# Biases of a two-layer gradient sweep: added by VectorE in PSUM in place of TensorE matmuls

### What does this kernel compute?

```python
def _lmm(Ws, bs, x):
    for i in range(2):
        x = x + silu(x @ Ws[i] + bs[i])
    return x

x = _layernorm(h)                                   # 8 x 1500 tokens of 256
keys, queries, values = x @ Wk, x @ Wq, x @ Wv
alr = sigmoid(x @ Wlr + blr) * MAX_ALR
def loss_fn(params):
    preds = _lmm(*params, keys).reshape(-1, D)
    per_tok = mean((preds - values.reshape(-1, D)) ** 2, axis=-1)
    return sum(per_tok * alr.reshape(-1))
gWs, gbs = grad(loss_fn)((Ws, bs))
retrieved = _lmm(adamw_step(Ws, gWs), adamw_step(bs, gbs), queries)
h = h + retrieved
...                                                 # experts' feed-forward layers
```

### What was edited?

The bias matmuls of both layers leave the sweep. Ahead of the sweep one matmul spreads both biases over 125 rows into PSUM and VectorE copies them to `bias_rows`. In each step VectorE adds the row to the bank of each layer, in place and for both tiles at once, and ScalarE's activations wait for that addition instead of for the matmul. The first layer's addition is the first instruction of VectorE's step; the second layer's stands behind `shift`. On ScalarE the cast of the next pair's x_t now stands ahead of the second layer's Silu, and on VectorE its low part stands ahead of `diff`.

```diff
+        bias_rows = sb("bias_rows", [TOK, 2, 1, D])
...
 # ScalarE, step
                     if s.has(CUR):
                         k = s.slot(CUR, 2)
-                        act.wait_ge(z0_filled, s.n(CUR))
+                        act.wait_ge(zb0_ready, s.n(CUR))
...
+                    if s.has(NORM):
+                        act.wait_ge(xt_filled, s.n(NORM))
+                        if s.has(NORM + 2):
+
+                            act.wait_ge(v_filled, s.n(NORM + 2))
+                            act.wait_ge(x_stored[s.slot(NORM + 2, 2)], s.stores(NORM + 2))
+                        nc.scalar.copy(x_t[:, s.slot(NORM, 2), :, HI], turned(p_k)).then_inc(xth_ready, 1)
                     if s.has(CUR):
-                        act.wait_ge(z1_filled, s.n(CUR))
+                        act.wait_ge(zb1_ready, s.n(CUR))
                         if s.has(CUR + 1):
                             act.wait_ge(dz0_ready, s.n(CUR + 1))
                         nc.scalar.activation(pair(p_dx), pair(p_z1), ACT.Silu).then_inc(s1_ready, 1)
-                    if s.has(NORM):
-                        act.wait_ge(xt_filled, s.n(NORM))
-                        if s.has(NORM + 2):
-
-                            act.wait_ge(v_filled, s.n(NORM + 2))
-                            act.wait_ge(x_stored[s.slot(NORM + 2, 2)], s.stores(NORM + 2))
-                        nc.scalar.copy(x_t[:, s.slot(NORM, 2), :, HI], turned(p_k)).then_inc(xth_ready, 1)
...
 # VectorE
+                    dve.wait_ge(biases_filled, 1)
+                    nc.vector.tensor_copy(bias_rows[:, :, 0, :], pair(p_z1))
+
+                def add_bias(bank, l):
+                    return nc.vector.tensor_tensor(pair(bank), pair(bank),
+                                                   bias_rows[:, l].broadcast_to([TOK, 2, D]), ALU.add)
 
                 def step(s):
+                    if s.has(CUR):
+                        dve.wait_ge(z0_filled, s.n(CUR))
+                        add_bias(p_z0, 0).then_inc(zb0_ready, 1)
                     if s.has(TAP):
                         pool_rows(s)
...
                     if s.has(CUR):
+                        dve.wait_ge(z1_filled, s.n(CUR))
+                        add_bias(p_z1, 1).then_inc(zb1_ready, 1)
+                    if s.has(NORM):
+                        dve.wait_ge(xth_ready, s.n(NORM))
+                        low_turned(x_t[:, s.slot(NORM, 2)], p_k).then_inc(xt_ready, 1)
+                    if s.has(CUR):
                         dve.wait_ge(s1_ready, s.n(CUR))
...
                         nc.vector.tensor_tensor(diff[:, :, :], u[:, :, :], pair(p_dx), ALU.add).then_inc(diff_ready, 1)
-                    if s.has(NORM):
-                        dve.wait_ge(xth_ready, s.n(NORM))
-                        low_turned(x_t[:, s.slot(NORM, 2)], p_k).then_inc(xt_ready, 1)
...
 # TensorE
+                mm(p_z1[0:TOK, :], bias_on[:, :], bias[:, :, :].rearrange("p l d -> p (l d)"), start=True,
+                   stop=True).then_inc(biases_filled, 1)
...
-                def layer(dst, turned_in, w, l=None):
+                def layer(dst, turned_in, w):
 
                     for a in range(2):
                         out = dst[0:TOK, a * D:(a + 1) * D]
-                        last = product(out, lambda h, k: turned_in[:, a, h, k, :], lambda h, k: w[:, h, k, :],
-                                       stop=l is None)
-                        if l is not None:
-                            last = mm(out, bias_on[:, :], bias[:, l, :], start=False, stop=True, skip_group_check=True)
+                        last = product(out, lambda h, k: turned_in[:, a, h, k, :], lambda h, k: w[:, h, k, :])
                     return last
...
-                        layer(p_z0, xt, w_z, 0).then_inc(z0_filled, 1)
+                        layer(p_z0, xt, w_z).then_inc(z0_filled, 1)
...
-                        layer(p_z1, x1_t, w_1, 1).then_inc(z1_filled, 1)
+                        layer(p_z1, x1_t, w_1).then_inc(z1_filled, 1)
```

More of the change, by code:

```diff
@@ L237, in gradient_sweep @@
         setup_v = sem("setup_v")
+        biases_filled = sem("biases_filled")
+        zb0_ready = sem("zb0_ready")
+        zb1_ready = sem("zb1_ready")
         half_ready = sem("half_ready")
@@ L577, in step @@
                                              scale=rstd[:, k, 1:2], bias=shift[:, k, 1:2]).then_inc(xn_ready, 1)
-                    if s.has(CUR):
-                        act.wait_ge(z1_filled, s.n(CUR))
-                        if s.has(CUR + 1):
-                            act.wait_ge(dz0_ready, s.n(CUR + 1))
-                        nc.scalar.activation(pair(p_dx), pair(p_z1), ACT.Silu).then_inc(s1_ready, 1)
                     if s.has(NORM):
@@ L589, in step @@
                         nc.scalar.copy(x_t[:, s.slot(NORM, 2), :, HI], turned(p_k)).then_inc(xth_ready, 1)
+                    if s.has(CUR):
+                        act.wait_ge(zb1_ready, s.n(CUR))
+                        if s.has(CUR + 1):
+                            act.wait_ge(dz0_ready, s.n(CUR + 1))
+                        nc.scalar.activation(pair(p_dx), pair(p_z1), ACT.Silu).then_inc(s1_ready, 1)
                     if s.has(CUR):
```

### What does the profiler show before the change?

How to read it: one execution, slowest core, us unless ns; L and a number is a source line. 1 busy time by engine, 2 the same in 40 slices (tenths; PEclk the granted TensorE clock), 3 DMA queues, 4 the chain that set the end, 5 groups by cost and what they waited for, 6 DMA issues and landing times.

```text
span 2634.6 us, 45685 instructions
## 1 busy us (share of the span) xinstructions
PE 2525.8 (96%) x15540; PEld 2260.1 (86%) x15540; DVE 1620.8 (62%) x3318; ACT 1602.5 (61%) x2806; POOL 742.5 (28%) x843
## 2 busy tenths in 40 slices
PE   2999999999569999999999999999999999999998
PEld 2999999999458888888888888888888888888887
DVE  3777777776656656565565656556565665656554
ACT  2666666666346656666665666666666666666665
POOL 5888888885340011011001101001011001101100
PEclk9999999999779999999999999999999999999999
DMA  3232322221330021111012111011211012111000
GB/s 125 98 112 107 112 103 100 98 92 57 106 100 25 24 63 32 54 42 39 27 33 64 32 49 46 9 58 32 64 32 44 21 33 63 32 55 34 24 9 9
DMA packets 82029, 148.85 MB, mean 56 GB/s; under 512 B 5327, under 2 KB 74802, under 8 KB 79794
## 3 DMA queue, kind: packets, MB, share of 16 engines
q1 hardware_dynamic: 81794, 145.97, 17.1%
HBM read 72.22 MB, written 49.15 MB: 46 GB/s over the span
## 4 chain that ended last, share of the span: by engine, by line
PE 71%; POOL 1%; issue 0%; DVE 0%; DMA 0%; SPq 0%; ACT 0%; ACTq 0%; DVEq 0%; POOLq 0%
PE p L1407 61%; PE p_z L1407 7%; PE p_t L1413 2%; PE p_z L1460 1%; POOL ffn_w L1178 0%; DMA acc<-in_L_ffn_W_dram 0%; PE p_z L1474 0%; POOL rstd L1161 0%; POOL feat L1172 0%; SPq L1127 0%; POOL var_eps L1156 0%; SPq L1088 0%; DVE ffn_w L1390 0%; PE p_z L1470 0%; DVE xn L1356 0%
## 5 line engine op out<-in xcount | busy, mean ns | idle before, releaser
L1407 PEld LDWEIGHTS p<-ffn_w,h2s 128*125 128x125 f32 x4608 | 580.2, 186 | 26.7 <-issue 5.2
L1407 PE MATMUL p<-ffn_w,h2s 128*125 128x256 f32 x4608 | 600.6, 283 | 2.2 <-DVE h2s L1284 2.2
L1407 PE MATMUL p<-h1s,ffn_w 128*128 128x500 f32 x2304 | 566.1, 394 | 1.6 <-DVE h1s L1284 1.6
L1407 PE MATMUL p<-xt_use,ffn_w 128*128 128x500 f32 x2304 | 560.7, 392 | 0.0
L1284 DVE TENSOR_TENSOR h2s<-h2f,h2s 128x500 fp32r<-128x500 f32 x384 | 261.1, 680 | 416.3 <-ACT h2s L1198 414.7
L1193 ACT ACTIVATE h2f<-p,bn_shift,bn_scale 128x500 f32<-128x500 f32 x384 | 295.2, 769 | 336.2 <-PE p L1407 336.2
L1407 PEld LDWEIGHTS p<-xt_use,ffn_w 128*128 128x128 f32 x2304 | 426.1, 188 | 80.7
L1407 PEld LDWEIGHTS p<-h1s,ffn_w 128*128 128x128 f32 x2304 | 420.2, 188 | 79.0 <-DVE h1s L1284 2.0
L1284 DVE TENSOR_TENSOR h1s<-h1f,h1s 128x500 fp32r<-128x500 f32 x384 | 261.0, 680 | 215.2 <-ACT h1s L1198 210.2
L1277 DVE SCALAR_TENSOR_TENSOR acc<-p,gate,acc 125x256 f32<-125x256 f32 x768 | 330.0, 475 | 93.2 <-PE p L1407 67.5
L1193 ACT ACTIVATE h1f<-p,bn_shift,bn_scale 128x500 f32<-128x500 f32 x384 | 295.5, 769 | 44.6 <-PE p L1407 44.6
(11 more groups left out here) (214 smaller groups left out, 3627.6 us busy)
## 6 DMA issues: line engine op xcount, KB each, us to landing
xt_dram<-x_t SPq DMA_DIRECT2D x48, 500.0 KB, 3.3
x_t<-xt_dram SPq DMA_DIRECT2D x96, 250.0 KB, 7.7
xt_use<-xt_new SPq DMA_DIRECT2D x24, 1000.0 KB, 10.1
h_dram<-hbuf SPq DMA_DIRECT2D x24, 500.0 KB
res<-h_dram SPq DMA_DIRECT2D x96, 125.0 KB
out_dram<-acc SPq DMA_DIRECT2D x24, 500.0 KB
rows<-in_x_dram SPq DMA_DIRECT2D x8, 1250.0 KB
rows<-in_x_dram SPq DMA_DIRECT2D x8, 1000.0 KB
```

What stands on the lines that cost most here:

```text
L1407: last = mm(dst, left(h, k), right(g, k), start=start and n == 1, stop=stop and n == 3 * KT, skip_group_check=True)
```

### How fast was the old version?

| | |
|---|---|
| time, median of 3 runs | 2636.44 us (2635.86 to 2636.48) |
| the profiled execution's own time | 2636.39 us, span 2634.6 us |
| mean granted TensorE clock | 0.987 |
| PE busy | 2525.8 us (96%) |
| DVE busy | 1620.8 us (62%) |
| ACT busy | 1602.5 us (61%) |
| POOL busy | 742.5 us (28%) |

### Did it help?

New time over old: 1.0294, so slower.

The changed kernel takes 2714.18 us (median of 4 runs, 2713.8 to 2714.76) against 2636.46 us before: 1.0294 of the time, 95% interval 1.0276 to 1.0312, 77.7 us more. The direction was forecast, the size was not: 28 us were expected.

What follows compares the result with a forecast made beforehand. A loop through all engines was taken to bind the gradient sweep as tightly as TensorE; 0.2 + 0.6 - 0.2, about 0.6 us a step over 47 loops, gave 28 us more: 2664 us, range 2650 to 2681.

Steps and rivals of the forecast that it cites:

- a loop through all engines: Gradient sweep: second layer, Silu and gates, dz1, turned dz1, dx product, turn of x1, gradient; binds as tightly as TensorE.
- TensorE's queue alone: Gradient sweep, rival: TensorE sets the pace, additions fit VectorE's idle time; 22 us saved, 2615 us; faster had chance 0.10.
- The two additions, less the matmuls: Loop of each sweep step: 0.2 + 0.6 - 0.2, about 0.6 us net, 28 us over 47 loops.
- make dz1 0.2 us later: Second layer: addition adds 0.69 us ahead of Silu, matmuls worth 0.24 go, ScalarE's moved cast mostly hides under the addition.
- a wait of 0.2 that was already there: Between dz1 and dx: a wait for ScalarE's cast absorbs 0.2 to 0.3 us in five steps of six.
- What stands behind dz1 in VectorE's queue keeps its durations: VectorE from dz1 to the low half of turned dz1: the first layer's addition makes everything 0.6 us later.
- the preamble's matmul and copy: Ahead of the sweep: the matmul and copy that prepare the bias rows add under 1 us.
- TensorE keeps its clock: TensorE in the gradient sweep: the prediction named no change of clock and gave it no time.

### Why was the prediction right in direction and wrong in size?

The change costs 77.7 us (2636.46 to 2714.18); 28 us were forecast. The main cause of the measured slowdown is a collision of VectorE with GpSimd that the first layer's addition sets off. The first layer's addition stands on VectorE between dz1 and the maximum over the input rows. It holds the maximum back by 0.6 us, GpSimd's sum over dz1 now starts first, and the maximum is held up until that sum is done: 1.95 us on average in place of 1.22. With GpSimd's sum moved a little later and nothing else changed, the maximum took 1.22 us again and the kernel 2665.4 us: 48.8 of the 77.7 us were gone, with the falls of TensorE's clock (below) among them. The sweep is measured below from its first dz1 to its last, 47 distances of a step.

Point by point:

- *The bound was a loop through all engines and not TensorE's queue alone.* Right. TensorE gave up the bias matmuls of each step and was then idle for 86.7 us of the sweep, where it had been idle for 2.7; the time lies ahead of the dx product (dz1 times the second layer's weights), which waits for the low half of the turned dz1 from VectorE.
- *The two additions, less the matmuls, cost 0.6 us in each of 47 steps, 28 us.* Right: with the sum moved, the 47 steps took 624.2 us against 597.8 before, 26.4 us or 0.56 a step. The terms fit too. The second layer's addition was to make dz1 0.2 us later; from the layer's product to dz1 the steps took 255.8 us against 245.1, 0.23 a step. The first layer's was to cost 0.6 us less a wait of 0.2 that was already there; from dz1 to the dx product they took 204.2 us against 188.5, 0.33 a step. With the second layer's addition alone the 47 steps stayed at 597.4 us, because its 0.23 us were then won back between dz1 and dx, in part from that wait. That wait stood in 37 of the 48 steps, where the forecast had five of six.
- *What stands behind dz1 in VectorE's queue keeps its durations.* This step failed. The forecast moved the queue as a block by 0.6 us. But the maximum had started only 0.16 us ahead of GpSimd's sum, and the order turned round. In the sweep 37 maxima of 1024 columns and 7 of 1280 took 0.71 us more each, which makes 31 us. In the kernel before, with no addition at all and only the statistics put ahead of the maximum, the maximum took 1.90 us on average and the kernel 2659.1 us, 22.0 more. The hint stood in the page of before: GpSimd's sum over dz1 took 2160 ns on average, where the sum over dz0, of the same shape, took 1275 ns from 100 to 640 us. It was not read.
- *TensorE keeps its clock.* Not said, but taken for granted, and wrong. In nine of the 47 steps the granted clock fell below full, to 0.50 (1.2 GHz) in the one that is shown, behind 1.8 to 2.1 us of idle time, and these steps took 15.6 to 15.9 us in place of about 14.0. With twelve more matmuls put into that time, whose results are not used, the clock of the sweep was 1.00, and the sweep took 14.0 us less. No step fell with GpSimd's sum moved, where TensorE's matmuls waited there for 1.4 us at most, nor with the first layer's addition alone, where the maximum was held up as well and they waited for 1.6 us at most. So the held-up maximum has its part in the falls, but does not bring them about by itself.

The sum for the sweep: 26.4 us of additions, 14.0 of clock, and the remaining 33.0 for the held-up maximum (31 by its rows) make 73.4 us. Outside the sweep the profiled execution was 1.9 us longer ahead of it, where the forecast had under 1 us for the preamble's matmul and copy, and 3.1 us longer behind it. That last part was not tested; the same stretch, with the same instructions, took 1971 to 1979 us in the kernels run.

The page "SBUF — State Buffer" of the Trainium skill, section "Who interferes with whom", says that a VectorE instruction with two SBUF inputs contends with a GpSimd instruction that reads SBUF, that the port pair they share is an exclusive lock, and that the order of issue decides who waits. The traces agree: the maximum reads two slices of `rows` and went from 1.22 to 1.95 us, GpSimd's sum went from 2.19 to 1.28 us, and whichever began second ended 1.1 us behind the other. The additions, with one operand in PSUM, kept their 0.69 us. That it is these ports, and not something else that the two engines share, no run here shows separately.

### What carries over to other kernels?

Before an instruction is put ahead of another on VectorE, look at what GpSimd does at that moment: if two instructions of one shape on GpSimd differ in duration (here 2192 and 1275 ns), one of them may be held up by VectorE, as it was here, and a shift of a few tenths of a microsecond can turn round who waits. The cheap cure is to move GpSimd's instruction: it was off the critical path here, and a later place for it gave back 48.8 us. An idle time on TensorE can cost more than its length, since the clock may fall behind it (here 1.6 us more in each of nine steps); read the granted clock of the stretch and not only the sum of the waits.

### What did the hardware show that was not expected?

- The collision is one of order: the later instruction was lengthened by a little less than what was left of the earlier one, and the earlier kept its own duration. GpSimd's sum took 2.20 us behind the maximum, 0.92 more than its 1.28, with 1.06 us of the maximum left; the maximum took 2.01 us behind the sum, 0.79 more than its 1.22, with 0.93 us of the sum left.
- VectorE's `shift`, 125x2 and with two SBUF operands, went from 298 to 756 ns on average in the changed kernel. The second layer's addition, right behind it, waited for it: in the step shown, `shift` ran from 306.39 to 307.22 us and the addition began at 307.15, where the layer's last matmul had ended at 306.99. `shift` ended there with GpSimd's second tap addition, which ran from 305.92 to 307.21; that this held it up is likely, but was not tested, and neither was what it costs.
- TensorE's clock fell in nine of 47 steps, every fourth or fifth, behind 1.8 to 2.1 us of idle time; in the one shown it stood at 0.50 for some 3 us. In most of the other steps the idle time was as long and the clock stayed at full speed. What decides which steps fall stays open.
